# Attention and experts put into one block, and two weight splits moved from turns 6, 7 to turns 10, 11

## The chip, the cores and the metric

One core of a Trainium2 chip runs the whole program. The time is device microseconds of that core, from launch to end. The core has five engines with a queue each: PE (TensorE, matrix products), DVE (VectorE), ACT (ScalarE), POOL (GpSimd) and SP (SyncE, which here only issues DMAs). They meet in semaphores: an instruction may wait for a count and may raise one when it is done.

## The reference, cut to what matters

A vision layer on 64 images: patches to tokens, an attention among the heads of the tokens, and a layer of four experts of which each token uses one.

```python
tokens = einsum('npd,hd->nph', patches, W) + b            # 12544 tokens, 768 -> 192
h = tokens
h = h + attn(layernorm(h))     # 12 heads, differential: softmax(q1 k1) v - lambda * softmax(q2 k2) v
h = h + ffn(layernorm(h))      # gate: argmax over 4 experts, then one expert per token:
#   h1 = gelu(x @ w1[e] + b1[e]);  out = h1 @ w2[e] + b2[e]   (192 -> 768 -> 192)
```

In this kernel the attention's score tensor of a token is heads by heads (12 x 12, twice), so one tile of 128 tokens needs nothing of another tile.

## The kernel before, in words

The program has three stages, each a `nc.Block()` with a part for each engine: `prepare` (loads, folded gate weights), `attend` (patches, attention, gate, and the scatter of every token's row to the region of its expert in the tensor `rows` in device memory) and `experts` (36 tiles of 384 rows, each read back from `rows`, normalised, put through one expert and scattered to `out`). At the end of a Block every engine drains and they all meet in a barrier before the next Block begins. In the trace that carries the line of the `with` statement: L124 for `prepare`, L377 for `attend`, L874 for `experts`.

`attend` is a pipeline over turns. In turn t every engine does one step of several tiles: PE the patches of tile t, the transpose and the q, k, v products of tile t-3, the transposed sum of tile t-8 and the output product of tile t-9; DVE the product of q and k of tile t-4 (`at_qk_prod`, L568), its sum (L604), the residual row of tile t-10 (L575) and, for pairs of tiles, the steps of the softmax; POOL the product of weights and v of tile t-7 (`at_av_prod`, L739, in two pieces) and from turn 20 on the scatter of the tile t-20 (L753). There are 98 tiles. PE may write `at_p_k` (L469) only when DVE has read the one before it (L568), and may write `at_p_o` (L442) only when DVE has made the row before it (L575). The order within a turn is the order of the code, on each engine apart.

Beside that, DVE splits the first weight `w1` of each expert in two parts (L555 takes the upper bits, L558 the rest), and SP stores both (L387, L388). `SPLIT_IN` says in which turn each of the four experts is split; the split stands at the head of DVE's turn. There are two buffers for raw weights, so experts 2 and 3 are loaded only when the parts of 0 and 1 have been stored. SP goes through a fixed list: pads, stores and raw loads of the four experts, copies of the four `w2`, then the patches group by group (L230), each behind the matmuls that free its buffer. When DVE has made the tables of tiles (`table_done`), SP fills the ends of the regions with pads (L407) and loads the weights of the first two tiles' experts (L806, L812).

`experts` begins on SP with the rows of tiles 0 and 1 (L879, L880). DVE normalises the rows (L940, L944, L947), PE transposes them (L1007), DVE and ACT split them, PE does the up product (L1018) and the down product (L1031), POOL scatters the result (L926, three for each tile).

Of the kernel before, what the change touches and what calls it, by code (L numbers as in the profile page):

```python
# [26 lines left out]
I32 = mybir.dt.int32  # L27
ACT = mybir.ActivationFunctionType
# [7 lines left out]
D = 192  # L36
# [196 lines left out]
def attend(nc, sem, c, a, dram):  # L233
# [4 lines left out]
    SPLIT_IN = {4: (0, 1), 6: (2,), 7: (3,)}  # L238
# [13 lines left out]
    with ExitStack() as ctx:  # L252
# [124 lines left out]
        with nc.Block() as block:  # L377
            @block.sync
            def _(sp):

                sp.wait_ge(pad_set, 2)
                for t in range(SPARE):
                    sp.dma_start(dram["rows"][SPARE_ROW + t * TILE:SPARE_ROW + (t + 1) * TILE, :]
                                 .rearrange("(p i) d -> p i d", p=128), pad[:]).then_inc(padded, 16)
                for e in range(E):
                    sp.wait_ge(w_low, e + 1)
                    sp.dma_start(dram["w1_part"][e, :, 0], w1_high[e % 2][:]).then_inc(w_stored, 16)  # L387
                    sp.dma_start(dram["w1_part"][e, :, 1], c["w1"][e % 2][:]).then_inc(w_stored, 16)  # L388
                    if e + 2 < E:
                        sp.wait_ge(w_stored, 32 * (e + 1))  # L390
                        load_raw(sp, c, a, e % 2, e + 2)
                for e in range(E):
                    row = dram["w2"][e]
                    sp.dma_start(row[:, 0:KH * D].rearrange("p (k d) -> p k d", k=KH),
                                 a["w2"][e].rearrange("(k p) d -> p k d", k=KH)).then_inc(w2_stored, 16)
                    sp.dma_start(row[:, KH * D:KH * D + KH], a["b1T"][e]).then_inc(w2_stored, 16)
                    sp.dma_start(row[:, KH * D + KH:W2_ROW], a["b2"][e].partition_broadcast(128)).then_inc(w2_stored, 16)
                for g in range(2, GROUPS):
                    sp.wait_ge(patch_done, (g - 1) * GT)
                    load_patches(sp, c, a, g % 2, g * GTOK)  # L400

                sp.wait_ge(table_done, 3)
                for e in range(E):
                    row = sp.value_load(fill_i[0:1, e:e + 1], min_val=0, max_val=ALL_ROWS - TILE)
                    sp.dma_start(dram["rows"][bass.ds(row, TILE), :].rearrange("(p i) d -> p i d", p=128),  # L407
                                 pad[:]).then_inc(padded, 16)
                sp.wait_ge(w_stored, 32 * E)
                sp.wait_ge(w2_stored, 48 * E)  # L410
# [4 lines left out]
                sp.wait_ge(padded, 16 * (SPARE + E))  # L415

            @block.tensor
            def _(pe):
                def step(i, u):
                    t = At(i, u, PATCH_AT)  # L420
                    if t.there:
                        if t.slot == 0:
                            pe.wait_ge(x_loaded[t.half], t.i * (16 * KI) + 16 * KI)
                        wait(pe, mean_done, t.tile)
                        for k in range(KI):
                            nc.tensor.matmul(p_h[:, 0:DG], x_sb[t.half][:, k, t.slot * 128:(t.slot + 1) * 128],  # L426
                                             c["WT"][:, k, :], start=k == 0, stop=False)
                        mm = nc.tensor.matmul(p_h[:, 0:DG], c["one_row"][:], c["bias"][:], start=False, stop=True)
                        mm.then_inc(patch_done, 1)
                    t = At(i, u, NORM_AT)  # L430
                    if t.there:
                        pe.wait_ge(xn_done, t.tile + 1)
                        wait(pe, xt_copied, t.tile)
                        for k in range(ND):
                            mm = nc.tensor.transpose(p_xT[:, k, 0:128], xn[t.two][:, k * KD:(k + 1) * KD], c["ident"][:])  # L435
                        mm.then_inc(xt_done, 1)
                    t = At(i, u, OUT_AT)
                    if t.there:
                        pe.wait_ge(yt_copied, t.tile + 1)
                        wait(pe, h1_done, t.tile)  # L440
                        for k in range(2):
                            mm = nc.tensor.matmul(p_o[:, 0:DG], yT[:, k, :], c["WoT"][:, k, :],  # L442
                                                  start=k == 0, stop=k == 1)
                        mm.then_inc(out_done, 1)
                    t = At(i, u, PLACE_AT)
                    if t.there and t.last:

                        pe.wait_ge(chosen_done, t.group + 1)
# [668 lines left out]
```

## Time and profile before

| what | us |
|---|---|
| median of 3 runs | 1294.18 (1293.77 to 1300.01) |
| the profiled execution | 1295.7 |
| its span, first to last instruction | 1293.5 |
| mean granted TensorE clock | 0.970 |

The profile lists for each engine when it was busy and, ahead of an idle stretch, what ended it. Times of rows count from the first instruction of the span. An "SPq" or "POOLq" is the sequencer of an engine: its DMA issues, branches and drains, which are not counted as busy. A clock of 1.00 is 2.4 GHz, 0.50 is 1.2 GHz.

### The profile page before, as it was taken

The page shows a single profiled execution, that of the slowest core. Times are in us where ns is not written, and L with a number is a line of the kernel's source. Part 1 is how long each engine was busy: PE and PEld are TensorE (multiplying, and loading weights), DVE is VectorE, ACT ScalarE, POOL GpSimd, SP SyncE. Part 2 cuts the span into 40 slices and gives each one's busy share as a digit, 9 for nine tenths or more (in the row PEclk, how much of TensorE's full clock was granted, in tenths as well). Part 3 has the DMA queues.
Part 4 walks back from the last instruction along what each step waited for, and adds up shares of the span by engine and source line. Part 5 has one row for each costly group of instructions (what it writes and reads, how often), then busy time and mean ns, then how long its engine had stood idle before and what let it go on. Part 6 is the DMA issues. An engine that isn't in the chain of part 4 may idle for free. (4 is left out here: it accounts for less than half of the span.)

```text
span 1293.5 us, 22968 instructions
## 1 busy us (share of the span) xinstructions
PE 1194.3 (92%) x7336; PEld 1075.4 (83%) x7336; DVE 921.2 (71%) x1346; ACT 529.3 (41%) x1614; POOL 872.8 (67%) x849
## 2 busy tenths in 40 slices
PE   5879999999999999999999987159999999999996
PEld 4668888888888888888888876159999999999995
DVE  2699999999999999999999995134444444444441
ACT  0434445444544454444544442123433343334331
POOL 1166789889898998988889898524444445444542
PEclk9989999999999999999999998669999999999998
DMA  9584020220211202112020000448777777777770
GB/s 293 213 142 165 1 96 24 92 99 14 99 47 68 99 13 99 59 56 99 14 101 14 13 16 14 159 160 264 228 258 250 262 241 256 251 256 245 253 255 11
DMA packets 71998, 171.36 MB, mean 132 GB/s; under 512 B 23727, under 2 KB 45468, under 8 KB 67314
## 3 DMA queue, kind: packets, MB, share of 16 engines
q1 hardware_dynamic: 62034, 150.85, 35.9%
q0 software_dynamic: 9888, 19.54, 4.4%
q8 instruction: 42, 0.69, 0.2%
q14 instruction: 34, 0.28, 0.1%
HBM read 142.42 MB, written 31.68 MB: 135 GB/s over the span
## 5 line engine op out<-in xcount | busy, mean ns | idle before, releaser
L739 POOL TENSOR_TENSOR at_av_prod<-at_weight,at_qv 128x1536 f32<-128x1536 f32 x196 | 438.8, 2259 | 64.2 <-PE at_p_yT L481 63.0
L568 DVE TENSOR_TENSOR at_qk_prod<-at_qv,at_p_k 128x2304 f32<-128x2304 f32 x98 | 250.0, 2551 | 25.6 <-ACT at_qv L540 20.1
L604 DVE TENSOR_REDUCE at_score<-at_qk_prod 128x288 f32<-128x2304 f32 x98 | 249.3, 2544 | 0.1
L926 POOL DMA_INDIRECT out<-experts_y_out,experts_token x108 | 109.6, 1015 | 182.4 <-DVE experts_y_out L973 180.3
L992 ACT ACTIVATE experts_hT<-experts_p_he,w 128x384 f32<-128x384 f32 x216 | 125.7, 582 | 230.8 <-PE experts_p_he L1018 225.0
L426 PE MATMUL at_p_h<-WT,x_sb 128*128 128x196 f32 x1176 | 217.1, 335 | 2.9 <-ACT at_unread L521 2.2
L1031 PE MATMUL experts_p_oe<-w,experts_hT 128*128 128x192 f32 x1296 | 216.6, 326 | 0.0
L481 PE MATMUL at_p_yT<-ident,at_av_prod 128*128 128x128 f32 x1764 | 212.1, 275 | 3.4 <-POOL at_av_prod L739 3.4
L1031 PEld LDWEIGHTS experts_p_oe<-w,experts_hT 128*128 128x128 f32 x1296 | 209.8, 190 | 0.0
L481 PEld LDWEIGHTS at_p_yT<-ident,at_av_prod 128*128 128x128 f32 x1764 | 201.7, 142 | 6.0 <-POOL at_av_prod L739 3.8
L1018 PE MATMUL experts_p_he<-experts_xn_part,w_part 128*128 128x384 f32 x1080 | 200.3, 343 | 1.8 <-DVE experts_xn_part L961 1.8
L426 PEld LDWEIGHTS at_p_h<-WT,x_sb 128*128 128x128 f32 x1176 | 197.5, 194 | 4.1 <-ACT at_unread L521 3.3
L1018 PEld LDWEIGHTS experts_p_he<-experts_xn_part,w_part 128*128 128x128 f32 x1080 | 189.7, 190 | 2.2 <-issue 2.2
L464 PE MATMUL at_p_qv<-WqkvT,at_xT 96*128 96x384 f32 x392 | 148.7, 502 | 2.7 <-ACT at_xT L507 2.7
L973 DVE TENSOR_TENSOR experts_y_out<-experts_p_oe,experts_h1b 128x192 f32<-128x192 f32 x108 | 38.6, 357 | 128.3 <-PE experts_p_oe L1031 128.3
L753 POOL DMA_INDIRECT rows<-at_rows,at_slot x98 | 102.3, 1044 | 18.1 <-issue 11.9
L507 ACT COPY at_xT<-at_p_xT 96x256 f32<-96x256 f32 x98 | 36.0, 368 | 167.4 <-PE at_p_xT L435 167.4
L545 ACT COPY at_yT<-at_p_yT 128x256 f32<-128x256 f32 x98 | 36.5, 372 | 155.7 <-PE at_p_yT L481 155.7
L469 PEld LDWEIGHTS at_p_k<-WqkvT,at_xT 96*128 96x128 f32 x392 | 69.5, 191 | 34.9 <-DVE at_qk_prod L568 9.3
L464 PEld LDWEIGHTS at_p_qv<-WqkvT,at_xT 96*128 96x128 f32 x392 | 68.1, 190 | 36.3 <-ACT at_xT L507 4.3
L442 PE MATMUL at_p_o<-WoT,at_yT 128*128 128x196 f32 x392 | 84.4, 338 | 10.3 <-DVE at_rows L575 8.4
L947 DVE TENSOR_SCALAR experts_xn_e<-experts_x_in,experts_mv_e,experts_rstd_e 128x256 f32<-128x256 f32 x108 | 40.1, 427 | 68.1 <-POOL experts_rstd_e L909 68.1
(126 smaller groups left out, 1428.5 us busy)
## 6 DMA issues: line engine op xcount, KB each, us to landing
w_part<-w_part SPq DMA_DIRECT2D x36, 1536.0 KB, 6.6
x_sb<-xT SPq DMA_DIRECT2D x84, 448.0 KB, 6.2
w<-w_rows SPq DMA_DIRECT2D x36, 675.0 KB, 3.9
experts_x_in<-rows SPq DMA_DIRECT2D x36, 288.0 KB, 3.3
experts_x_in<-rows SPq DMA_DIRECT2D x36, 103.5 KB, 3.0
w_part<-at_w_high SPq DMA_DIRECT2D x4, 768.0 KB, 4.9
w_part<-w SPq DMA_DIRECT2D x4, 768.0 KB, 6.8
w_rows<-w SPq DMA_DIRECT2D x4, 576.0 KB, 13.8
```

What stands on the lines that cost most here:

```text
L426: nc.tensor.matmul(p_h[:, 0:DG], x_sb[t.half][:, k, t.slot * 128:(t.slot + 1) * 128], c["WT"][:, k, :], start=k == 0, stop=False)
L442: mm = nc.tensor.matmul(p_o[:, 0:DG], yT[:, k, :], c["WoT"][:, k, :], start=k == 0, stop=k == 1)
L464: nc.tensor.matmul(p_qv[:, 0:2 * D].rearrange("p (x f) -> p x f", x=2), xT[:, k, :], c["WqkvT"][:, k, :].rearrange("p (x f) -> p x f", x=3 ...
L481: mm = nc.tensor.matmul(p_yT[:, k, 0:128], av_prod[t.two][:, at:at + 128], c["ident"][:], is_transpose=True, start=n == 0, stop=n == piece ...
L568: nc.vector.tensor_tensor(qk_prod[:].rearrange("p (h k f) -> p h k f", h=HEADS, k=HEADS), q.broadcast_to([128, HEADS, HEADS, DV]), k.broad ...
L604: nc.vector.reduce_sum(score[t.parity][:, t.two * HEADS:(t.two + 1) * HEADS] .rearrange("p h k s -> p (h k s)"), qk_prod[:].rearrange("p ( ...
L739: last = nc.gpsimd.tensor_tensor(piece.rearrange("p (k h d) -> p k h d", k=HEADS, h=h1 - h0), w[:, :, h0:h1].broadcast_to(shape), v.unsque ...
L753: nc.gpsimd.indirect_dma_start(dram["rows"][0:ALL_ROWS, :], bass.IndirectOffsetOnAxis(ap=slot[t.half][:, t.slot:t.slot + 1], axis=0), rows ...
L926: nc.gpsimd.indirect_dma_start(out, bass.IndirectOffsetOnAxis(ap=token[u][:, i:i + 1], axis=0), y_out[u][:, i, :], None, bounds_check=N - ...
L992: nc.scalar.activation(hT[:, m, :], p_h[(KH * u + m) % 4][:, 0:TILE], ACT.Gelu, bias=b1[u][:, m:m + 1]).then_inc(gelu_done, 1)
L1018: mm = nc.tensor.matmul(p_h[(KH * u + m) % 4][:, 0:TILE], w1_part[u][:, wp, k, m * 128:(m + 1) * 128], xn_part[u][xp][:, k, :], start=n == ...
L1031: mm = nc.tensor.matmul(p_o[(SLOTS * u + i) % 2][:, 0:D], hT[:, k, i * 128:(i + 1) * 128], w2[u][:, k, :], start=k == 0, stop=k == KH - 1)
```

## The change

`attend` and `experts` are given the same Block, so each engine goes from its last instruction of `attend` to its first of `experts` with no drain and no barrier. POOL no longer waits for its scatters at the end of `attend`; SP waits for all 14 scatter semaphores, in the new place ahead of the first loads of rows. The weights of tile 1's expert are loaded behind the rows of tiles 0 and 1 and no longer ahead of them. The splits of experts 2 and 3 go from turns 6 and 7 to turns 10 and 11, and SP stores them behind the patches of group 2.

```diff
-    SPLIT_IN = {4: (0, 1), 6: (2,), 7: (3,)}
+    SPLIT_IN = {4: (0, 1), 10: (2,), 11: (3,)}
...
-        for e in range(E):
-            sp.wait_ge(w_low, e + 1)
-            sp.dma_start(dram["w1_part"][e, :, 0], w1_high[e % 2][:]).then_inc(w_stored, 16)
-            sp.dma_start(dram["w1_part"][e, :, 1], c["w1"][e % 2][:]).then_inc(w_stored, 16)
-            if e + 2 < E:
-                sp.wait_ge(w_stored, 32 * (e + 1))
-                load_raw(sp, c, a, e % 2, e + 2)
+        def store_part(e):
+            sp.wait_ge(w_low, e + 1)
+            sp.dma_start(dram["w1_part"][e, :, 0], w1_high[e % 2][:]).then_inc(w_stored, 16)
+            sp.dma_start(dram["w1_part"][e, :, 1], c["w1"][e % 2][:]).then_inc(w_stored, 16)
+
+        for e in range(2):
+            store_part(e)
+            sp.wait_ge(w_stored, 32 * (e + 1))
+            load_raw(sp, c, a, e, e + 2)
...
         for g in range(2, GROUPS):
             sp.wait_ge(patch_done, (g - 1) * GT)
             load_patches(sp, c, a, g % 2, g * GTOK)
+            if g == 2:
+                for e in range(2, E):
+                    store_part(e)
...
-        for j in range(2):
-            expert = expert_of(sp, c, j)
-            load_part(sp, c, dram, j, expert)
-            load_w2(sp, c, dram, j, expert)
+        expert = expert_of(sp, c, 0)
+        load_part(sp, c, dram, 0, expert)
+        load_w2(sp, c, dram, 0, expert)
         sp.wait_ge(padded, 16 * (SPARE + E))
...
         loop(pool, step)
-        for u in range(STEPS):
-            pool.wait_ge(scattered[u], 16 * (GROUPS // 2))
+    return scattered
...
+        for done in scattered:
+            sp.wait_ge(done, 16 * (GROUPS // 2))
         for j in range(2):
             load_rows(j, first_row_of(sp, c, j))
+        expert = expert_of(sp, c, 1)
+        load_part(sp, c, dram, 1, expert)
+        load_w2(sp, c, dram, 1, expert)
...
-    for phase in (lambda sem: prepare(nc, sem, c, a, passed), lambda sem: attend(nc, sem, c, a, dram),
-                  lambda sem: experts(nc, sem, c, a, dram, out, passed)):
-        with ExitStack() as stack:
-            phase(in_phase(stack))
+    with ExitStack() as stack:
+        prepare(nc, in_phase(stack), c, a, passed)
+    with ExitStack() as stack:
+        with nc.Block() as block:
+            scattered = attend(nc, block, in_phase(stack), c, a, dram)
+            experts(nc, block, in_phase(stack), c, a, dram, out, passed, scattered)
```

On DVE, before, from the end of turn 5 to the head of turn 7 (`at_w_high` and `w_0`, `w_1` are the split; the steps between belong to turn 6):

```order
L616 TENSOR_TENSOR at_score<-at_score,at_p_e 128x576
L555 TENSOR_SCALAR at_w_high<-w_0 128x1536
L558 TENSOR_TENSOR w_0<-w_0,at_w_high 128x1536
L568 TENSOR_TENSOR at_qk_prod<-at_qv,at_p_k 128x2304
L580 TENSOR_REDUCE at_p_e<-at_score 128x48
L585 RECIPROCAL at_p_e<-at_p_e 128x48
L590 TENSOR_SCALAR at_p_e<-at_p_e,neg_lambda 128x24
L597 TENSOR_TENSOR at_prob<-at_score,at_p_e 128x576
L604 TENSOR_REDUCE at_score<-at_qk_prod 128x288
L555 TENSOR_SCALAR at_w_high<-w_1 128x1536
L558 TENSOR_TENSOR w_1<-w_1,at_w_high 128x1536
L568 TENSOR_TENSOR at_qk_prod<-at_qv,at_p_k 128x2304
```

On DVE, now, the same two splits, from the end of turn 9 to the head of turn 11:

```order
L619 TENSOR_TENSOR at_score<-at_score,at_p_e 128x576
L558 TENSOR_SCALAR at_w_high<-w_0 128x1536
L561 TENSOR_TENSOR w_0<-w_0,at_w_high 128x1536
L571 TENSOR_TENSOR at_qk_prod<-at_qv,at_p_k 128x2304
L578 TENSOR_TENSOR at_rows<-at_p_o,at_h_sb 128x196
L583 TENSOR_REDUCE at_p_e<-at_score 128x48
L588 RECIPROCAL at_p_e<-at_p_e 128x48
L593 TENSOR_SCALAR at_p_e<-at_p_e,neg_lambda 128x24
L600 TENSOR_TENSOR at_prob<-at_score,at_p_e 128x576
L607 TENSOR_REDUCE at_score<-at_qk_prod 128x288
L558 TENSOR_SCALAR at_w_high<-w_1 128x1536
L561 TENSOR_TENSOR w_1<-w_1,at_w_high 128x1536
```

The split still stands ahead of the product of q and k of its turn; in turns 10 and 11 the row of `at_rows` stands behind that product as well.

On SP, before, at the end of `attend` and the beginning of `experts` (`w_part`, `w_0` and `w_1` are the weights of the first tiles, `experts_x_in` their rows):

```order
L806 DMA w_part<-w_part 128x3072
L812 ISA
L812 DMA w_0<-w_rows 128x1350
L794 TENSOR_LOAD expert_i
L794 ISA x2
L806 ISA
L806 DMA w_part<-w_part 128x3072
L812 ISA
L812 DMA w_1<-w_rows 128x1350
L377 UNCONDITIONAL_BRANCH
L875 UNCONDITIONAL_BRANCH
L790 TENSOR_LOAD row_i
```

On SP, now, from the first weight load to the rows of tile 0:

```order
L809 DMA w_part<-w_part 128x3072
L815 ISA
L815 DMA w_0<-w_rows 128x1350
L877 UNCONDITIONAL_BRANCH
L793 TENSOR_LOAD row_i
L793 ISA x2
L881 ISA
L881 DMA experts_x_in<-rows 128x3x192
L882 ISA
L882 DMA experts_x_in<-rows 128x3x69
```

The weights of tile 1 have gone from ahead of the rows to behind them, and the branch out of the Block (L377 before) is gone.

## Rows read from the trace of the kernel before

**Rows 1.** Busy time by stretch of the span: us, engines, clock, DMA share, GB/s.

```profile
69.32:79.56 10.24, 6.16 (x18) 5.55 (x18) 10.14 (x6) 1.60 (x3) 6.92 (x5) 0.50 0.81 217
...
200.00:400.00 200.00, 198.87 (x1262) 169.16 (x1261) 188.87 (x199) 96.75 (x352) 178.65 (x155) 1.00 0.19 69
```

**Rows 2.** PE by time, turns 6 to 10: start, us, what, idle before.

```profile
61.08 0.92 PE L469 MATMUL at_p_k<-WqkvT,at_xT 96*128 96x192 f32 x4 [1.53 <-DVE at_qk_prod L568]
...
73.40 1.65 PE L469 MATMUL at_p_k<-WqkvT,at_xT 96*128 96x192 f32 x4 [6.52 <-DVE at_qk_prod L568]
74.84 4.13 PE L426 MATMUL at_p_h<-WT,x_sb 128*128 128x196 f32 x12
...
79.73 0.42 PE L435 MATMUL at_p_xT<-ident,at_xn 128*96 128x128 f32 x2
...
95.00 0.83 PE L442 MATMUL at_p_o<-WoT,at_yT 128*128 128x196 f32 x4
```

**Rows 3.** DVE by time, splits in turns 6 and 7, and turn 10.

```profile
55.81 0.95 DVE L555 TENSOR_SCALAR at_w_high<-w 128x1536 int32<-128x1536 int32 x1
56.80 1.76 DVE L558 TENSOR_TENSOR w<-w,at_w_high 128x1536 f32<-128x1536 f32 x1
...
65.65 2.20 DVE L555 TENSOR_SCALAR at_w_high<-w 128x1536 int32<-128x1536 int32 x1
67.88 3.00 DVE L558 TENSOR_TENSOR w<-w,at_w_high 128x1536 f32<-128x1536 f32 x1
...
91.47 2.55 DVE L568 TENSOR_TENSOR at_qk_prod<-at_qv,at_p_k 128x2304 f32<-128x2304 f32 x1
93.93 0.35 DVE L575 TENSOR_TENSOR at_rows<-at_p_o,at_h_sb 128x196 f32<-128x196 f32 x1
```

**Rows 4.** POOL by time, the two products in turns 7 and 10.

```profile
64.09 5.17 POOL L739 TENSOR_TENSOR at_av_prod<-at_weight,at_qv 128x1536 f32<-128x1536 f32 x2
...
92.37 4.47 POOL L739 TENSOR_TENSOR at_av_prod<-at_weight,at_qv 128x1536 f32<-128x1536 f32 x2 [1.75 <-PE at_p_yT L481]
```

**Rows 5.** Line L739 on POOL: duration ns min/median/max, then ACT's `at_xn` in turn 8.

```profile
L739 POOL TENSOR_TENSOR at_av_prod<-at_weight,at_qv x196: 1557/2604/2960, 64.1 to 808.8; 128x1536 f32<-128x1536 f32 x98, 128x768 f32<-128x768 f32 x98
...
78.14 0.53 ACT L501 ACTIVATE at_xn<-at_h_sb,at_shift,at_rstd 128x192 f32<-128x192 f32 x1
```

**Rows 6.** Lines of the Block ends and of the scatters, on POOL: ns min/median/max.

```profile
L124 POOLq DRAIN  x1: 414/414/414, 2.2 to 2.2; - x1
...
L377 POOLq DRAIN  x1: 8067/8067/8067, 835.9 to 835.9; - x1
...
L874 POOLq DRAIN  x1: 8883/8883/8883, 1284.4 to 1284.4; - x1
...
L753 POOL DMA_INDIRECT rows<-at_rows,at_slot x98: 956/1066/1248, 173.0 to 830.6; - x98
...
L926 POOL DMA_INDIRECT out<-experts_y_out,experts_token x108: 966/971/1119, 868.6 to 1282.1; - x108
```

**Rows 7.** SP and DVE by time around the end of `attend`.

```profile
832.06 0.36 SPq L812 DMA_DIRECT2D w<-w_rows  x1
...
833.75 0.51 SPq L812 DMA_DIRECT2D w<-w_rows  x1
...
844.97 0.69 SPq L879 DMA_DIRECT2D experts_x_in<-rows  x1
845.84 0.57 SPq L880 DMA_DIRECT2D experts_x_in<-rows  x1
...
849.34 0.88 DVE L940 BATCH_NORM_STATS2 experts_stats_e<-experts_x_in 128x6 f32<-128x192 f32 x3 [23.59 <-DMA experts_x_in<-rows]
```

**Rows 8.** DMA issues of tile 0's and tile 1's `w2`, of tile 0's rows: us to landing.

```profile
w<-w_rows SPq DMA_DIRECT2D x1, 675.0 KB, 9.6
...
w<-w_rows SPq DMA_DIRECT2D x1, 675.0 KB, 13.2
...
experts_x_in<-rows SPq DMA_DIRECT2D x1, 103.5 KB, 3.5
```

More of the change, by code:

```diff
@@ L230, in load_patches, with attend @@
         sp.dma_start(c["x_sb"][half][:, k, :], a["xT"][k, :, bass.ds(row, GTOK)]).then_inc(c["x_loaded"][half], 16)
-def attend(nc, sem, c, a, dram):
+def attend(nc, block, sem, c, a, dram):
     PATCH_AT = 0
-    SPLIT_IN = {4: (0, 1), 6: (2,), 7: (3,)}
+    SPLIT_IN = {4: (0, 1), 10: (2,), 11: (3,)}
     STD_AT = 1
@@ L812, in load_w2, with experts @@
     sp.dma_start(c["w2"][u][:], dram["w2"][bass.ds(expert, 1)].rearrange("o p f -> (o p) f")).then_inc(c["w2_loaded"][u], 16)
-def experts(nc, sem, c, a, dram, out, passed):
+def experts(nc, block, sem, c, a, dram, out, passed, scattered):
     with ExitStack() as ctx:
@@ new lines, in _, with copy_upper, step @@
+        @block.scalar
+        def _(act):
+            def copy_upper(j, u):
+                act.wait_ge(x_masked, ND * (j + 1))
+                nc.scalar.copy(xn_part[u][0][:, 0, :], x_upper[:, 0, :]).then_inc(x_high, 1)
+                nc.scalar.copy(xn_part[u][0][0:KB, 1, :], x_upper[0:KB, 1, :]).then_inc(x_high, 1)
+            def step(j, u):
+                for m in range(KH):
+                    act.wait_ge(up_done, KH * j + m + 1)
+                    if m == 0:
+                        act.wait_ge(w2_loaded[u], round_of(j, u, WL))
+                    nc.scalar.activation(hT[:, m, :], p_h[(KH * u + m) % 4][:, 0:TILE], ACT.Gelu,
+                                         bias=b1[u][:, m:m + 1]).then_inc(gelu_done, 1)
+                if later(j):
+                    copy_upper(j + 1, 1 - u)
+            copy_upper(0, 0)
+            loop(act, step)
@@ new lines, in _, with transposes, step @@
+        @block.tensor
+        def _(pe):
+            def transposes(j, u):
+                pe.wait_ge(xn_done, SLOTS * (j + 1))
+                wait(pe, x_low, ND * j)
+                for k in range(ND):
+                    for i in range(SLOTS):
+                        mm = nc.tensor.transpose(p_t[k][:, i * 128:(i + 1) * 128], xn[u][:, i, k * 128:(k + 1) * 128],
+                                                 c["ident"][:])
+                    mm.then_inc(t_done, 1)
+            def step(j, u):
+                pe.wait_ge(part_loaded[u], round_of(j, u, WL))
+                pe.wait_ge(x_high, 2 * (j + 1))
+                pe.wait_ge(x_low, ND * (j + 1))
+                for m in range(KH):
+                    wait(pe, gelu_done, KH * j + m - 3)
+                    for n, (wp, k, xp) in enumerate(UP_JOBS):
+                        mm = nc.tensor.matmul(p_h[(KH * u + m) % 4][:, 0:TILE],
+                                              w1_part[u][:, wp, k, m * 128:(m + 1) * 128], xn_part[u][xp][:, k, :],
+                                              start=n == 0, stop=n == len(UP_JOBS) - 1)
+                    mm.then_inc(up_done, 1)
+                if later(j):
+                    transposes(j + 1, 1 - u)
+                pe.wait_ge(w2_loaded[u], round_of(j, u, WL))
+                pe.wait_ge(gelu_done, KH * j + KH - 2)
+                for i in range(SLOTS):
+                    wait(pe, y_done, SLOTS * j + i - 1)
+                    for k in range(KH):
+                        if i == 0 and k == KH - 2:
+                            pe.wait_ge(gelu_done, KH * (j + 1))
+                        mm = nc.tensor.matmul(p_o[(SLOTS * u + i) % 2][:, 0:D], hT[:, k, i * 128:(i + 1) * 128],
+                                              w2[u][:, k, :], start=k == 0, stop=k == KH - 1)
+                    mm.then_inc(down_done, 1)
+            transposes(0, 0)
+            loop(pe, step)
```

953 lines of the change are left out of this document (450 added, 503 removed).

## The prediction

> **What bounds the kernel now.** I read the busy time by stretch first, then PE, DVE and POOL in order of time through the first turns, and then the hand-over between the two large stages. In steady `attend` PE is busy 198.87 of 200 us [rows 1], so there every us that PE waits is lost and nothing off PE counts. PE is not the bound in two places. One is the start of the pipeline: in turn 6 PE stands 1.53 us and in turn 7 6.52 us, both times until DVE's `at_qk_prod` [rows 2], which starts only behind a split of the first weight [rows 3]. The other is the end of `attend`: DVE stands 23.59 us until the rows of tile 0 have landed [rows 7], and within this stand POOL's drain at the end of the Block takes 8.07 us, from 835.9 on [rows 6].
>
> The sum is made against the profiled execution, 1295.7 us (span 1293.5). The median of the runs shown, 1294.18, is 1.5 below it; the forecast is the median plus the sum of the changes.
>
> **Splits taken out of turns 6 and 7.** The split in turn 6 costs 0.95 + 1.76 = 2.7 us of DVE, the one in turn 7 2.20 + 3.00 = 5.2 [rows 3]. PE's waits for `at_qk_prod` are 1.53 + 6.52 = 8.05 [rows 2], so nearly all 7.9 us lie on the path; I count 7.8. After the long wait the clock stands at 0.50, from 69.32 to 79.56 [rows 1]: the patches' matmuls take 4.13 us, and the transpose of turn 8 starts at 79.73 [rows 2], though its input `at_xn` was ready at 78.14 + 0.53 = 78.67 [rows 5]. So the low clock costs another 1.0. What is late next is this same softmax chain, which begins as much earlier too. Removed: 8.8 us.
>
> **Splits put into turns 10 and 11.** Here POOL works on its products 4.47 us of each turn [rows 4]. In turn 7 they met: POOL's first piece ran from 64.09, DVE's L555, begun at 65.65, took 2.20 us for 0.95, POOL's two pieces together 5.17 for 4.47, and L558 took 3.00 for 1.76 [rows 3, 4]. So one stands while the other runs a whole instruction. The pieces of L739 take 2.96 and 1.56 us [rows 5]. In turn 10 DVE comes to its head at 91.47 [rows 3] and POOL to its product at 92.37 [rows 4]: L555 is through by 92.4, L558 waits for the first piece until 92.37 + 2.96 = 95.33 and ends at 97.09, 5.6 us late. For turn 11 I take the price of turn 7, 5.2. Queued behind the split on DVE are `at_qk_prod`, the row of `at_rows` and the softmax; PE's `at_p_o` waits for that row, which in turn 10 is done at 93.93 + 0.35 = 94.28, and starts at 95.00 [rows 2, 3]. So 0.7 us is hidden, once, since DVE has hardly any idle time in which to catch up. Added to PE: 5.6 + 5.2 - 0.7 = 10.1, and a stretch of low clock behind such waits as before, 1.0: 11.1 us. Net of the two moves: +2.3.
>
> Bounds: if the two engines never meet, 2 x 2.7 - 0.7 = 4.7 is added, without a low clock; net -4.1. If POOL is ahead both times and DVE waits for both pieces, each split costs 0.95 + 1.76 + 2.96 + 1.56 = 7.2, together 13.7, and if the low clock is paid in full once (half of the 4.13 of the patches and of the 1.65 of `at_p_k` [rows 2], which run at half the clock, is 2.9) 2.9 more; net 13.7 + 2.9 - 8.8 = +7.8. The value taken is nearest to the rows of turn 7, where two such engines did meet. The Trainium skill (SBUF — State Buffer, "SBUF: two separate sides") says that DVE and GpSimd share a pair of ports as an exclusive lock, held for the whole instruction by whichever starts first. By this rule turn 10 is decided by which engine comes first, and rows 3 and 4 put 0.9 us between them; the trace of turn 7 agrees with the rule.
>
> **SP's new order in the first 100 us** costs nothing. The `w2` copies come earlier, the stores of experts 2 and 3 are queued behind group 2's patches, and nobody needs these until the end of `attend`. Behind them in SP's queue stand group 3's patches, whose own wait is for the end of turn 13, later than turn 11's split. Were the cover gone, PE would stand at turn 21, ten turns later.
>
> **The hand-over.** Before: rows of tile 0 issued at 844.97 and 845.84, landed 3.5 us after the second, at 849.3 [rows 7, 8]. Tile 1's `w2`, issued at 833.75, landed 13.2 us later, at 847.0, and the rows behind it in the same queue 2.3 us after that [rows 7, 8]. Now: the drain is gone. It began at 835.9, when POOL's wait for the last scatter was over, so SP's new wait ends there; from the drain's end at 835.9 + 8.07 = 844.0 to the first rows at 844.97 SP needs 1.0 us (table load, registers), so the rows are issued at 836.9 and 837.8. But tile 0's weights, issued at 832.06, land 9.6 us later, at 841.7 [rows 7, 8], and the rows are behind them in the queue: 841.7 + 2.3 = 844.0. Gain 849.3 - 844.0 = 5.3 us, not the 8.07 of the drain. It is at most 8.5 (3.5 us from the second issue, as if the queue were clear: 841.3, which gains 8.0, and with SP's first wait a little shorter 8.5), at least 4, if the rows need half as long again as 2.3 us behind the weights. Tile 1's weights now come behind the rows. They took 847.0 - 841.7 = 5.3 us behind tile 0's, so they land near 850, and all of tile 0 (normalising, transposes, both products) goes ahead of them: hidden. If that cover were gone, it would cost at most these 5.3.
>
> **The drain at the end.** This speaks against the change. POOL's drain took 0.41 us where nothing had been scattered, 8.07 after the 98 scatters of L753 and 8.88 after the 108 of L926 [rows 6]. (8.88 - 8.07) / 10 = 0.081 us for each, and 0.081 x 98 = 7.9 leaves 0.1 to 0.2. So the length goes with the number of indirect DMAs since the last drain. In one Block there are 206: 0.15 + 0.081 x 206 = 16.8 us at the end of the program, where nothing hides it, 8.0 more than now. Bounds: 0 (the price is flat, or old entries are cleared on the way) to 8.0. I take 8.0, because the line through the two rows with scatters ends at 0.15 for none, near the third row.
>
> **Sum:** 2.3 - 5.3 + 8.0 = +5.0 us, 1300.7 for the profiled execution, and 1294.2 + 5.0 = 1299.2 for the median. About 0.5%, 6.5 us, is what a measurement of this kernel can tell from no change, so this counts as no change, on the slow side.
>
> **Rivals.**
> - The drain's price is flat. For it: only two rows with scatters, 8.07 and 8.88, are not far apart. Against it: they differ just as 98 and 108 do. 2.3 - 5.3 = -3.0: 1291.2. The Trainium skill (VectorE: DVE Perf Modes, "The DRAIN you can't avoid") has the DRAINs of the preamble and postamble constant, about 12 ns on all five engines; that speaks for a flat price, but rows 6 show 8067 and 8883 ns on POOL, and the measurement decides.
> - Slower: DVE and POOL meet worse. Without the low clock in turn 8 DVE comes later against PE and POOL than in the rows, and falls behind both pieces in turns 10 and 11: 13.7 + 1.0 - 8.8 = +5.9 in place of +2.3. It decides from the point where DVE reaches a split after POOL has begun, which is 0.9 us later than rows 3 and 4 have it in turn 10. With the drain: 5.9 - 5.3 + 8.0 = +8.6: 1302.8.
> - The splits are mostly hidden (4.7 - 8.8 = -4.1), because DVE falls into POOL's pause. Against it: POOL's pause lies at the end of a turn and the split at its head. With the longer drain -1.4: 1292.8; with a flat drain -9.4: 1284.8.
> - The rows still wait for more than the scatters, so the change does not do what it says: the drain at 835.9 is the only thing between the last scatter and the barrier, and it is taken out, so I give this nothing of its own.
>
> **How the numbers follow.** Forecast 0.50, flat drain 0.18, the worse meeting 0.20, hidden splits 0.09, hidden and flat 0.03. The forecast has some 2 us to either side of its own, from how the granted clock falls in the thin turns at both ends of `attend`. Over +6.5: a fifth of the forecast (0.10), most of the worse meeting (0.16), together 0.26. Under -6.5: the last case and a tail of the flat drain, 0.07. The rest, 0.67, is within 0.5%. The range goes from 1290, which takes in the flat drain's 1291.2, to 1303, which takes in the 1302.8.
>
> **What would show it.** POOL's last drain at 16.8 us (8.9 if flat), and none between the stages. No wait of PE for `at_qk_prod` of 6.5 us in turn 7; two waits of PE for `at_rows` of some 4 to 6 us in turns 10 and 11, with L558 stretched to 3 us and more; a steady turn from turn 12 on that starts some 2 us later than before. Rows of tile 0 landing 8 us behind the last scatter and not 13.4. The forecast is wrong if the last drain is below 10 us, or if PE starts its `at_p_o` of turn 12 earlier than before.

## The result and the profile after

The changed kernel takes 1290.12 us in the median (1286.48 to 1290.61, 8 runs), against 1295.11 (1293.57 to 1300.01, 8 runs) for the kernel before beside it: a ratio of 0.9948, 95% interval 0.9931 to 0.9966. By the ratio that is 6.7 us less (4.4 to 8.9). The forecast was 1299.2. The prediction was on the wrong side of no change. The profiled execution of after is its fastest, 1286.48 us with a span of 1284.7; so its rows lie 3.6 us below the median.

The table follows both kernels' profiled executions through the same events (times from the start of the span). "Turn n" is the start of PE's patches of that turn.

| event | before | after | lead of after |
|---|---|---|---|
| turn 5 | 48.46 | 46.90 | 1.6 |
| turn 9 | 84.62 | 76.14 | 8.5 |
| turn 13 | 114.63 | 110.20 | 4.4 |
| last scatter of `attend` issued | 830.60 | 826.29 | 4.3 |
| DVE's first statistics of tile 0's rows | 849.34 | 838.50 | 10.8 |
| end of the last down product | 1280.87 | 1271.58 | 9.3 |
| span | 1293.5 | 1284.7 | 8.8 |

Of the 4.4 us at turn 13, 1.6 were there at turn 5, ahead of every split that was moved; that is a difference of these two executions and not of the change (turn 5 starts at 46.89 in e4, which has the kernel before's splits, and at 48.53 in e5, which has the changed kernel's). So after wins twice: 2.9 us from turn 5 to turn 13, and 6.5 at the hand-over. It gives 1.5 back in `experts` and 0.5 at the end.

The 1.5 us are one wait of PE, which the profile before does not have. PE of after, then POOL of after and of before at the same scatter, the 114th indirect DMA (98 of `attend` and the 16th of `experts`):

```profile
925.44 0.87 PE L1014 MATMUL experts_p_te<-ident,experts_xn_e 128*128 128x128 f32 x6 [1.44 <-DVE experts_xn_e L954]
...
918.27 1.09 POOL L933 DMA_INDIRECT out<-experts_y_out,experts_token  x1 [5.25 <-issue]
```

```profile
927.12 1.09 POOL L926 DMA_INDIRECT out<-experts_y_out,experts_token  x1 [3.10 <-DVE experts_y_out L973]
```

The changed kernel starts this scatter 2.99 us behind the end of the row that it scatters, where 0.89 is usual, so POOL is 2.1 us late with the next tile. PE's wait follows from that: it waits for DVE's `experts_xn_e`, and DVE for POOL's `experts_rstd_e`, which stands behind the scatters in POOL's queue. All nine profiled executions without POOL's drain between the stages (after twice, e1, e3, e4, e5, e7, e8, e9) have this at the 114th, a stand of 5.1 to 5.3 us, and a wait of PE behind it, 1.4 to 1.5 us (0.4 in e1); the three with that drain (before and e2 twice) have neither. The section on the drain comes back to the number 114.

The end of the program comes next, since it carried the forecast. Lines of the Block's end on POOL, duration in ns as min/median/max, then start; it answers to L377 and L874 in [rows 6]:

```profile
L1089 POOLq DRAIN  x1: 9301/9301/9301, 1275.2 to 1275.2; - x1
```

There is one drain where there were two, and it is 9.30 us long: 0.42 more than before's last, not 16.8 us.

DVE of after in turns 10 and 11 by time (start, us, what), against [rows 3]:

```profile
82.32 0.95 DVE L558 TENSOR_SCALAR at_w_high<-w 128x1536 int32<-128x1536 int32 x1
83.31 1.76 DVE L561 TENSOR_TENSOR w<-w,at_w_high 128x1536 f32<-128x1536 f32 x1
84.98 2.55 DVE L571 TENSOR_TENSOR at_qk_prod<-at_qv,at_p_k 128x2304 f32<-128x2304 f32 x1
...
92.43 0.95 DVE L558 TENSOR_SCALAR at_w_high<-w 128x1536 int32<-128x1536 int32 x1
93.41 1.76 DVE L561 TENSOR_TENSOR w<-w,at_w_high 128x1536 f32<-128x1536 f32 x1
```

POOL of after in the same turns, against [rows 4], and then PE's waits there, against [rows 2]:

```profile
83.89 5.51 POOL L742 TENSOR_TENSOR at_av_prod<-at_weight,at_qv 128x1536 f32<-128x1536 f32 x2 [1.74 <-PE at_p_yT L484]
...
94.59 4.91 POOL L742 TENSOR_TENSOR at_av_prod<-at_weight,at_qv 128x1536 f32<-128x1536 f32 x2 [3.80 <-PE at_p_yT L484]
```

```profile
64.25 0.92 PE L472 MATMUL at_p_k<-WqkvT,at_xT 96*128 96x192 f32 x4 [0.73 <-DVE at_qk_prod L571]
...
69.58 0.42 PE L438 MATMUL at_p_xT<-ident,at_xn 128*96 128x128 f32 x2 [1.89 <-ACT at_xn L504]
...
87.95 0.90 PE L445 MATMUL at_p_o<-WoT,at_yT 128*128 128x196 f32 x4 [1.27 <-DVE at_rows L578]
...
98.05 0.90 PE L445 MATMUL at_p_o<-WoT,at_yT 128*128 128x196 f32 x4 [0.74 <-DVE at_rows L578]
```

Both splits take their plain 0.95 + 1.76 us. Here DVE is the first of the two and POOL pays: 5.51 and 4.91 us for its usual 4.47. PE's wait of turn 7 is down from 6.52 to 0.73, and the two new waits are 1.27 and 0.74, not 4 to 6. In turn 8 PE now waits 1.89 us for ACT's `at_xn`, and the granted clock is at 0.50 (1.2 GHz) from 72 to 75 us, behind that wait.

The hand-over on SP of after, and the instruction of DVE that it releases, against [rows 7]:

```profile
827.73 0.36 SPq L815 DMA_DIRECT2D w<-w_rows  x1
833.67 0.68 SPq L881 DMA_DIRECT2D experts_x_in<-rows  x1
834.53 0.57 SPq L882 DMA_DIRECT2D experts_x_in<-rows  x1
...
838.82 0.33 SPq L815 DMA_DIRECT2D w<-w_rows  x1
```

```profile
838.50 0.88 DVE L947 BATCH_NORM_STATS2 experts_stats_e<-experts_x_in 128x6 f32<-128x192 f32 x3 [17.07 <-DMA experts_x_in<-rows]
```

From the last scatter's issue to DVE's statistics it is now 838.50 - 826.29 = 12.21 us, and was 849.34 - 830.60 = 18.74. The second part of the rows is issued 8.24 us behind the last scatter's issue (834.53), where it was 15.24 (845.84); from there to the statistics it takes 4.0 us, where it was 3.5.

### The profile page after: what moved, and what is told of

It reads as the page before. It is cut to its first block, busy times and chain, and to the rows that moved or that the text cites. A ratio compares the mean times of both kernels' runs of the same rounds, so it can differ in the third digit from the quotient of the medians.

```text
span 1284.7 us, 22956 instructions
## 1 busy us (share of the span) xinstructions
PE 1191.9 (93%) x7336; PEld 1072.8 (84%) x7336; DVE 919.9 (72%) x1346; ACT 530.1 (41%) x1614; POOL 873.1 (68%) x849
## 4 chain that ended last, share of the span: by engine, by line
PE 82%; DVE 8%; POOL 3%; issue 2%; DMA 1%; ACT 0%; SPq 0%; DVEq 0%; POOLq 0%; ACTq 0%
PE experts_p_oe L1038 16%; PE experts_p_he L1025 14%; PE at_p_h L429 13%; PE at_p_yT L484 12%; PE at_p_qv L467 9%; PE at_p_o L445 5%; PE at_p_k L472 4%; PE at_p_h L431 3%; DVE at_score L607 3%; DVE at_qk_prod L571 3%; PE at_p_xT L438 2%; PE experts_p_te L1014 2%; POOL at_av_prod L742 1%; POOL rows L756 1%; DVE at_p_e L613 1%
## 5 line engine op out<-in xcount | busy, mean ns | idle before, releaser
L429 PE MATMUL at_p_h<-WT,x_sb 128*128 128x196 f32 x1176 | 213.7, 332 | 2.9 <-ACT at_unread L524 2.2
L429 PEld LDWEIGHTS at_p_h<-WT,x_sb 128*128 128x128 f32 x1176 | 194.1, 192 | 3.8 <-ACT at_unread L524 3.1
```

## The experiments

Each is compared with runs of the kernel before on the same chip (medians 1294.68, 1295.25 and 1294.90 in the three sets). The last three columns are us of each run's profiled execution: the start of turn 13, the time from the last scatter's issue to DVE's statistics, the length of the last drain.

| run | median us | ratio to before (95%) | turn 13 | scatter to statistics | last drain |
|---|---|---|---|---|---|
| after | 1290.12 | 0.9948 (0.9931 to 0.9966) | 110.20 | 12.21 | 9.30 |
| e1_block_only | 1289.26 | 0.9963 (0.9951 to 0.9975) | 112.40 | 12.35 | 9.30 |
| e2_splits_only | 1294.68 | 0.9993 (0.9980 to 1.0007) | 114.24 | 18.74 | 8.88 |
| e4_no_first_drain | 1295.75 | 1.0012 (0.9996 to 1.0028) | 112.68 | 17.89 | 9.30 |
| e3_weights_first | 1293.98 | 0.9984 (0.9967 to 1.0001) | 110.05 | 17.44 | 9.30 |
| e5_no_last_drain | 1280.66 | 0.9876 (0.9854 to 0.9897) | 111.82 | 12.11 | none |
| e7_splits_in_tail | 1284.93 | 0.9921 (0.9903 to 0.9938) | 105.46 | 12.66 | 9.30 |
| e8_both | 1276.84 | 0.9859 (0.9838 to 0.9880) | 106.08 | 13.08 | none |
| e9_splits_mid_turn | 1302.51 | 1.0055 (1.0037 to 1.0073) | 125.86 | 12.32 | 9.30 |
| a2_after_again | 1288.12, one run | | 109.74 | 12.00 | 9.30 |
| e2b_splits_only_again | 1291.19, one run | | 110.04 | 18.84 | 8.88 |

### The two halves of the change apart

The changed kernel with the splits where they were:

```diff
-    SPLIT_IN = {4: (0, 1), 10: (2,), 11: (3,)}
+    SPLIT_IN = {4: (0, 1), 6: (2,), 7: (3,)}
```

> The changed kernel with the splits of experts 2 and 3 back in turns 6 and 7; one Block and the new order of SP stay. Theory A (moving the splits gained, as the two traces read: PE's turn 12 begins 4.4 us earlier): this run loses those 4 to 5 us, about 1294 to 1295, and keeps the 6.5 us of the hand-over less whatever the last drain has grown. Theory B (my prediction: the move costs 2.3 us and the gain is all hand-over): this run is 2 to 3 us faster than the changed kernel, 1287 to 1288. PE's wait for at_qk_prod in turn 7 is back at 6.5 us in both.

And the kernel before with only the splits (and SP's stores that belong to them) moved:

```diff
-    SPLIT_IN = {4: (0, 1), 6: (2,), 7: (3,)}
+    SPLIT_IN = {4: (0, 1), 10: (2,), 11: (3,)}
...
```

> The kernel before with the two splits in turns 10 and 11, stored behind group 2's patches; two Blocks, the old order of the first weight loads. Theory A: 4 to 5 us faster than before, 1290 to 1291, with L558 at 1.76 us both times (DVE reaches its split ahead of POOL's product). Theory B: 2.3 us slower, 1297, with L558 at 3 us or more.

The one Block carries the gain, 0.9963 alone. The splits alone are worth 0.9993, whose interval holds 1. Of the two theories on record for e1, neither gave the time: 1289.26 lies between 1287 to 1288 and 1294 to 1295. By the ratios the moved splits are worth 1.9 us (after beside e1) and 0.9 (e2 beside before); by the medians it is -0.9 and 0.0, so nothing that can be told from none. The trace of e2 shows why it can be so little: DVE, then POOL, then PE in turn 10.

```profile
82.41 3.66 DVE L560 TENSOR_SCALAR at_w_high<-w 128x1536 int32<-128x1536 int32 x1
86.10 3.00 DVE L563 TENSOR_TENSOR w<-w,at_w_high 128x1536 f32<-128x1536 f32 x1
```

```profile
82.30 5.18 POOL L744 TENSOR_TENSOR at_av_prod<-at_weight,at_qv 128x1536 f32<-128x1536 f32 x2 [1.75 <-PE at_p_yT L486]
```

```profile
91.98 1.65 PE L447 MATMUL at_p_o<-WoT,at_yT 128*128 128x196 f32 x4 [6.89 <-DVE at_rows L580]
```

Here POOL began at 82.30 and DVE at 82.41, 0.11 us behind, and DVE stood through POOL's pieces: 6.7 us for 2.7, and PE waited 6.89. This is the meeting that the prediction priced (5.6 us late in turn 10, 7.2 for the whole split at most). In after DVE began at 82.32 and POOL only at 83.89. The Trainium skill (SBUF — State Buffer, "SBUF: two separate sides") says that, of GpSimd and some of DVE's instructions, whichever starts first holds the shared pair of ports for its whole instruction. The rows agree piece by piece: 82.30 + 2.96 = 85.26 is the end of POOL's first piece, and 0.95 more is 86.2, where L560 ends (82.41 + 3.66 = 86.07).

To see whether the order is fixed by the code, both kernels were profiled once more.

> The changed kernel once more, for its trace. Theory (who comes first at a split, DVE or POOL, is settled anew in each execution by less than a us): the splits of turns 10 and 11 take 0.95 + 1.76 us again or one of them up to 3.66 + 3.00, with turn 13 between 110 and 114.6; the hand-over (last scatter's issue to DVE's first statistics of the rows, 12.21 us) and the last drain (9.30 us) repeat within 0.5 us. Rival (the first turns are the same in each execution): every row of the first turns repeats within 0.1 us.

> The kernel before with the two splits in turns 10 and 11, once more, for its trace. Theory (an order settled anew in each execution): the split of turn 10 need not take the 3.66 + 3.00 us of the first look; turn 13 anywhere from 110 to 114.6. Rival (the order of code in this kernel makes them meet each time): 3.66 + 3.00 us again, turn 13 at 114.2 within 0.3.

The changed kernel repeated its own rows: it was 0.45 us earlier at turn 9 as a whole, but turns 9 to 13 took 34.05 us again. The other, e2, did not: the same kernel, another execution, DVE in turn 10.

```profile
82.16 0.95 DVE L560 TENSOR_SCALAR at_w_high<-w 128x1536 int32<-128x1536 int32 x1
83.14 1.76 DVE L563 TENSOR_TENSOR w<-w,at_w_high 128x1536 f32<-128x1536 f32 x1
```

Its POOL piece began at 83.72, and turn 13 at 110.04 instead of 114.24, 4.2 us earlier. So the order is not fixed by the code. DVE reached the split at nearly the same time in both (82.41 and 82.16); it is POOL that moved, by 1.42 us, and POOL waits there for PE's `at_p_yT`. PE in turn 8, in the second execution of e2 and then in the first:

```profile
73.02 3.12 PE L486 MATMUL at_p_yT<-ident,at_av_prod 128*128 128x128 f32 x18
```

```profile
72.59 2.13 PE L486 MATMUL at_p_yT<-ident,at_av_prod 128*128 128x128 f32 x18
```

In the second execution the clock stood at 0.50 from 72 to 75 us, PE was later, POOL with it, and DVE came first. In the first the clock stayed at 1.00, PE and POOL were earlier, and POOL met the split. The two executions of after, e3 and e5 have the spell at 0.50 too, and in all four POOL starts 1.6 us behind DVE and the split takes its plain 0.95 + 1.76. Five executions with the spell and one without are few, but the chain can be followed row by row: the spell costs 1.7 us from turn 5 to 9 (29.24 for 27.58) and saves 5.6 from turn 9 to 13 (34.07 for 39.68).

The times fit two outcomes: 4 of e2's 12 lie between 1290.86 and 1291.65, the others between 1293.24 and 1298.35. They are no proof, as the kernel before, whose splits stay in turns 6 and 7, spreads as widely (1293.23 to 1302.02). That the slower executions of after (up to 1290.61) are such meetings is not shown; no profile of one was taken.

### The split set into the middle of POOL's product

In the changed kernel the loop with the two split instructions is moved behind `at_qk_prod`:

```diff
-                for e in SPLIT_IN.get(u, ()) if isinstance(i, int) and i == 0 else ():
...
+                for e in SPLIT_IN.get(u, ()) if isinstance(i, int) and i == 0 else ():
```

> The changed kernel, but in turns 10 and 11 DVE does its split behind the product of q and k and not ahead of it, so that it falls in the middle of POOL's product of that turn. Theory (a split costs its 2.7 us where DVE reaches it ahead of POOL's piece, and up to 5.2 us where POOL is inside a piece): both splits come out stretched, the subtraction at about 3 us in place of 1.76, PE starts turn 13 some 2 to 5 us later than the 110.20 of the changed kernel, and the time is 1292 to 1295. Rival (the place within the turn doesn't matter, since DVE catches up): turn 13 within 1 us of 110.2 and the time within 1.5 us of the changed kernel's 1290.1.

Measured 1302.51, 12 us over after, where 1292 to 1295 was expected; turn 13 starts 15.7 us later, where 2 to 5 was expected. DVE in turn 10, then PE's waits in turns 10 and 11:

```profile
91.01 2.79 DVE L570 TENSOR_SCALAR at_w_high<-w 128x1536 int32<-128x1536 int32 x1
93.84 3.00 DVE L573 TENSOR_TENSOR w<-w,at_w_high 128x1536 f32<-128x1536 f32 x1
```

```profile
97.25 1.65 PE L445 MATMUL at_p_o<-WoT,at_yT 128*128 128x196 f32 x4 [4.43 <-DVE at_rows L578]
...
111.79 1.65 PE L445 MATMUL at_p_o<-WoT,at_yT 128*128 128x196 f32 x4 [4.50 <-DVE at_rows L578]
```

The split of turn 11 takes 2.86 + 3.00 us. The stretching is as expected. The price is larger for two reasons: the edit moved the splits of turn 4 as well, which made turn 9 6.2 us late (82.30 against 76.14) before either of these splits; and from turn 9 to 13 it takes 43.6 us against 34.1, 9.5 more. DVE's four split instructions took 11.65 us (2.79 + 3.00 + 2.86 + 3.00) for 5.42, which is 6.2 more. On PE the same 9.5 us show as 8.93 us of waits for `at_rows` where after has 2.01, which is 6.9 more, and as 2.6 us of slower work behind them: the granted clock is 0.50 from 96 to 100 and from 110 to 114 us, and `at_p_o` takes 1.65 us in place of 0.83 [rows 2]. Because the edit moved all four splits, only the 9.5 us are the price of the place within turns 10 and 11.

### What the drain costs

Nothing of the reference is computed here: Blocks in which POOL issues a number of indirect DMAs and waits for them, each followed by its drain. The first has counts from 0 to 300, the second looks for the bound.

```python
COUNTS = (109, 111, 113, 115, 117, 119, 121, 125, 215, 250)
...
nc.gpsimd.indirect_dma_start(out, bass.IndirectOffsetOnAxis(ap=token[:, t % COLS:t % COLS + 1], axis=0), y[:], None)
...
```

> Computes nothing: ten Blocks one after the other in which POOL issues 0, 1, 10, 49, 98, 108, 130, 160, 206 and 300 indirect DMAs of 128 rows of 192 numbers to out, waits for all, and drains at the Block's end. If the drain goes with the number since the last drain: 0.15 + 0.081 n, so 0.2, 0.2, 1.0, 4.1, 8.1, 8.9, 10.7, 13.1, 16.8 and 24.5 us. If there is a bound between 108 and 206 (changed kernel: 9.3 us, that is 113 by the line): on the line up to 108, and 9.3 us for all above. If flat: 8 to 9 us wherever there is one DMA or more.

> No part of the reference is computed: ten Blocks in which POOL issues 109, 111, 113, 115, 117, 119, 121, 125, 215 and 250 indirect DMAs of 128 rows and waits for all, each followed by the drain at its end. Theory (the drain costs 0.081 us for each indirect DMA still on POOL's books, and the books are cleared by about 100 at once when they are full, somewhere above 108): up to a bound between 109 and 129 the drain goes on at 0.081 us each (8.9 us at 109), behind it it falls to 1.5 to 2.5 us; 215 gives about 9.4 and 250 about 4 us. Rival (no clearing by a full book, but by the age of the entries): drains that do not fall at one count, and that vary without a step.

The drains behind 49, 98, 160, 206 and 300 indirect DMAs (the first kernel), then behind 109, 113, 115, 215 and 250 (the second):

```profile
L122 POOLq DRAIN  x1: 4052/4052/4052, 86.3 to 86.3; - x1
...
L122 POOLq DRAIN  x1: 8041/8041/8041, 216.5 to 216.5; - x1
...
L122 POOLq DRAIN  x1: 4942/4942/4942, 746.8 to 746.8; - x1
...
L122 POOLq DRAIN  x1: 8694/8694/8694, 1014.8 to 1014.8; - x1
...
L122 POOLq DRAIN  x1: 8208/8208/8208, 1405.1 to 1405.1; - x1
```

```profile
L122 POOLq DRAIN  x1: 8955/8955/8955, 142.7 to 142.7; - x1
...
L122 POOLq DRAIN  x1: 9270/9270/9270, 449.2 to 449.2; - x1
L122 POOLq DRAIN  x1: 1262/1262/1262, 606.4 to 606.4; - x1
...
L122 POOLq DRAIN  x1: 1267/1267/1267, 1510.4 to 1510.4; - x1
L122 POOLq DRAIN  x1: 4121/4121/4121, 1830.9 to 1830.9; - x1
```

Up to 113 the prediction's line holds: 0.081 us for each. Behind that the first kernel met none of its theories (130 DMAs gave 2.49 us, where the line has 10.7 and a bound 9.3), and the second met the fall but not the 9.4 us expected for 215. Between 113 and 115 the drain falls from 9.27 to 1.26, and 115 and 215 cost the same. All these lie on one rule: at the 114th or 115th entry 101 old ones are dropped, and again 100 or 101 DMAs later (115 and 215 leave 14, 250 leaves 49, 206 leaves 105, 300 leaves 99 or 100). The rule is inferred from the lengths; no run shows what holds the entries. In these two kernels POOL does not stand longer ahead of the 114th (0.30 us, as ahead of the others), and the longest of the 1395 indirect DMAs of the second took 1.14 us. In the full kernels it does stand there, 2.1 us longer than with a drain between the stages. The count is the same, 114, so the clearing is the likely cause, but what POOL does in this time is not shown.

In after the drain of 9.30 us answers to 113 entries where this rule gives 105 for 206, so only 93 were dropped there. All seven profiled executions that scatter 206 times without a drain on the way, and then drain, have 9.30 us; why it is not 8.69 is open.

### Which part of the one Block pays

The kernel before without POOL's drain at the end of `attend`, barrier and order of loads kept:

```diff
-        with nc.Block() as block:
+        with nc.Block(no_gpsimd_drain=True) as block:
```

> The kernel before, but POOL doesn't drain at the end of the attention's Block; the barrier and all orders stay. If the hand-over is priced by the drain alone, the rows land 8 us earlier: 1287. If the rows stand in SP's queue behind tile 1's weights (landed at 847.0), they land at about 849 as before and the gain is 0 to 1 us: 1294 to 1295. For the last drain: if its length goes with all indirect DMAs since the last drain (0.081 us each), it is 16.8 us here; if it is bounded or flat, 8.9 to 9.3 as in the changed kernel.

The changed kernel with tile 1's weights ahead of the rows again:

```diff
-            expert = expert_of(sp, c, 0)
-            load_part(sp, c, dram, 0, expert)
-            load_w2(sp, c, dram, 0, expert)
+            for j in range(2):
+                expert = expert_of(sp, c, j)
+                load_part(sp, c, dram, j, expert)
+                load_w2(sp, c, dram, j, expert)
```

> The changed kernel, but SP loads the weights of tile 1 (as well as tile 0) ahead of its wait for the scatters, as the kernel before did. Theory Q (queue): the rows stand behind 4.4 MB of weights in SP's queue, land some 17 to 18 us after the last scatter's issue (18.7 before, 12.2 in the changed kernel, 17.9 with the drain alone taken out), and the time is 5 us over the changed kernel: 1294 to 1295. Theory D (the drain was the price): the rows land 12 to 13 us after the last scatter and the time is the changed kernel's 1290.

Neither gains what after does: 1.0012 and 0.9984, both with 1 in the interval. SP and DVE of e4, then of e3:

```profile
831.74 0.53 SPq L812 DMA_DIRECT2D w<-w_rows  x1
836.55 0.68 SPq L879 DMA_DIRECT2D experts_x_in<-rows  x1
```

```profile
846.47 0.88 DVE L940 BATCH_NORM_STATS2 experts_stats_e<-experts_x_in 128x6 f32<-128x192 f32 x3 [22.74 <-DMA experts_x_in<-rows]
```

```profile
829.24 0.55 SPq L816 DMA_DIRECT2D w<-w_rows  x1
832.55 0.68 SPq L882 DMA_DIRECT2D experts_x_in<-rows  x1
```

```profile
843.54 0.88 DVE L945 BATCH_NORM_STATS2 experts_stats_e<-experts_x_in 128x6 f32<-128x192 f32 x3 [22.38 <-DMA experts_x_in<-rows]
```

With both sets of weights in the queue the rows need 9.9 us from issue (836.55) to statistics in e4 and 11.0 in e3, against 4.8 in after (833.67 to 838.50). So the 8.07 us drain was nearly all hidden behind tile 1's weights: taking it out alone gives 18.74 - 17.89 = 0.85 us. Once it and the barrier are gone, the order of the weights gives 17.44 - 12.21 = 5.2 us. The order alone, with the drain kept, was not run. By the rows of before it could give little: the rows of tile 0 were issued only at 844.97, behind the drain, and landed 3.3 and 3.5 us after their issues, where the medians of all tiles are 3.3 and 3.0; so the estimate is 0.5 us at most. Then the gain of 6.5 needs both edits, and each uncovers the other.

### The last drain taken out, and the splits in the tail

The changed kernel without POOL's drain at the end of the program:

```diff
-            with nc.Block() as block:
+            with nc.Block(no_gpsimd_drain=True) as block:
```

> The changed kernel with POOL not draining at the end of its one Block (it still waits for all its scatters to have landed). The last drain of 9.3 us stands at the end of the span with nothing beside it: if it is part of the time, 1281 (9 us under the changed kernel). If something else must wait for the same thing behind the span, the span is 9 us shorter and the time stays 1290.

The changed kernel with the splits of experts 2 and 3 in turn 108, where all the products of q and k are past:

```diff
-    SPLIT_IN = {4: (0, 1), 10: (2,), 11: (3,)}
+    SPLIT_IN = {4: (0, 1), 108: (2, 3)}
...
-                if g == 2:
-                    for e in range(2, E):
-                        store_part(e)
+            for e in range(2, E):
+                store_part(e)
...
-                for e in SPLIT_IN.get(u, ()) if isinstance(i, int) and i == 0 else ():
+                for e in SPLIT_IN.get(i * STEPS + u, ()):
```

> The changed kernel with the splits of experts 2 and 3 in turn 108, where DVE has 5.3 us without work, stored behind the last patches. Theory A (the splits cost PE 4 us and more wherever they stand in the first turns): PE's turn 13 begins near 106 us (110.2 in the changed kernel, 112.4 to 114.6 with the splits in turns 6 and 7) and the time is 4 to 7 us under the changed kernel, 1283 to 1286, if POOL's scatters aren't held up in the tail. Theory B (what a split costs early comes back as fewer waits later): 1289 to 1290.

Both edits together:

> The two before together: splits in turn 108 and no last drain. If both gain alone and don't share anything, the gains add: about 1276 (1290 - 9 - 5).

The last drain is wholly exposed, as expected: the span ends 3.8 us behind the last down product (1275.07 to 1278.89), and 13.2 behind it in after; the median falls by 9.5 us to 1280.66. The splits in the tail of e7, DVE by time:

```profile
804.83 0.36 DVE L577 TENSOR_TENSOR at_rows<-at_p_o,at_h_sb 128x196 f32<-128x196 f32 x1 [2.99 <-PE at_p_o L444]
805.11 1.07 DVE L557 TENSOR_SCALAR at_w_high<-w 128x1536 int32<-128x1536 int32 x1
806.22 1.76 DVE L560 TENSOR_TENSOR w<-w,at_w_high 128x1536 f32<-128x1536 f32 x1
807.89 0.95 DVE L557 TENSOR_SCALAR at_w_high<-w 128x1536 int32<-128x1536 int32 x1
808.88 1.76 DVE L560 TENSOR_TENSOR w<-w,at_w_high 128x1536 f32<-128x1536 f32 x1
812.96 0.19 DVE L632 TENSOR_REDUCE at_p_e<-at_gate_sb 128x7 f32<-128x28 f32 x1 [2.32 <-POOL at_gate_sb L770]
```

They fall into idle time of DVE: it still waits 2.32 us behind them. But they are not free. Turn 13 starts at 105.46, 4.7 us before after's, and only 2.4 of that is left at the last scatter (823.92 against 826.29). POOL of e7 beside these splits, then the second of these instructions in after:

```profile
807.31 1.65 POOL L755 DMA_INDIRECT rows<-at_rows,at_slot  x1 [0.30 <-issue]
808.98 1.73 POOL L712 TENSOR_SCALAR at_veps_h<-at_squares_h 128x7 f32<-128x7 f32 x1
```

```profile
812.82 0.23 POOL L713 TENSOR_SCALAR at_veps_h<-at_squares_h 128x7 f32<-128x7 f32 x1
```

The scatter takes 1.65 us for 0.96, the one ahead of it 1.28 for 0.96, and the small instruction 1.73 for 0.23: POOL loses 2.5 us beside the splits, and every scatter behind stands in its queue. So here, too, the splits meet POOL, and half of what they gave is lost; the condition of the expectation (POOL's scatters not held up in the tail) did not hold, though the time came out in its range.

Together the two edits give 1276.84 us, ratio 0.9859 (0.9838 to 0.9880), near the 1276 that adding both gains gave. The 4 times lie within 0.6 us, but e7, with the same splits, has 6 within 3.9, so these four do not show that the spread is gone.

## Why the prediction was wrong

**The step that failed: the drain at the end, +8.0 us; measured +0.42.** That is 7.6 of the 11.7 us between the forecast of +5.0 and the measured -6.7. The 0.081 us for each indirect DMA was right, and so was the count of 206. What failed was to carry the line from 98 and 108 on to 206. It breaks behind 113, five past the last row [rows 6]. The prediction had that case as its lower bound ("old entries are cleared on the way"), and took the upper one since the line ends near the third row. That row speaks for the slope, not for how far it goes. Both of the signs that it named for being wrong came: a last drain below 10 us, and `at_p_o` of turn 12 earlier than before (105.57 against 110.00).

**Splits taken out, -8.8: over-priced.** From turn 5 to turn 9 before takes 36.16 us and after 29.24, so they gave 6.9. That turn 9 starts 8.5 us earlier is near the forecast by luck, since 1.6 of it was there at turn 5. PE's waits for `at_qk_prod` did fall as forecast, by 8.05 - 0.73 = 7.3. But something else is late next: PE waits 1.89 us for ACT's `at_xn` in turn 8, and the clock falls to 0.50 there as it did before, so the 1.0 us of clock was not won back. Only the first execution of e2, in which it did not fall, gives 36.16 - 27.58 = 8.6.

**Splits put in, +11.1: mis-sized for this execution.** From turn 9 to 13 after takes 34.06 us where four steady turns are 30.01: +4.05. This is near the bound "never meet" (4.7), but not for its reason: PE waits only 2.01 us, and the other 2.04 go to slower work behind the first wait, where the clock is at 0.50 from 90 to 92 us; that bound had no low clock. e2 with one meeting takes 39.68: +9.7. The price of a meeting was right in size: by the prediction's terms a split of 6.7 us, one of 2.7, less the 0.7 hidden, and 1.0 for the clock make 9.7. The parts differ, as PE waits 7.3 us and loses 2.4 by slower work. That they meet twice was a bet on 0.9 us of distance between rows 3 and 4, and taking the splits out of turns 6 and 7 changed that distance. The net of the move was forecast at +2.3. Against the 66.17 us of before from turn 5 to 13 the traces give -2.9 where the split comes first (after, its second execution, e3, e5 and the second of e2, all within 0.1 us) and +1.1 where it meets POOL in turn 10 (the first of e2).

**The hand-over, -5.3; measured -6.5.** Tile 0's `w2` landed 9.6 us behind its issue (827.73 to 837.29), as in [rows 8]; the rows landed 1.2 us behind it and not 2.3. The reason was right in the main, as e4 and e3 show: the rows' place in SP's queue decides, not the drain's 8.07 us. In after itself the queue is nearly clear, with 4.0 us from the second issue to the statistics. Tile 1's weights landed at 847.78 and PE used them from 859.86 on without a wait: hidden, as forecast.

**Left out: 1.5 us in `experts`.** The sum had nothing for the stand of POOL ahead of the 114th indirect DMA.

**Sum.** For the two profiled executions: -1.56 ahead of turn 5, -2.87 for the splits, +0.12 from turn 13 to the last scatter, -6.53 at the hand-over, +1.55 in `experts` and +0.5 at the end (0.4 of it the drain) make -8.8, the difference of the spans. For the kernels, with the splits anywhere from -2.9 to +1.1, it is -7.5 to -3.5, and the ratio says -6.7. With the drain's term alone put right the prediction would have been 2.3 - 5.3 + 0.4 = -2.6, 1291.6 us, on the right side. Of the rivals the flat drain (1291.2) came nearest to the time. By the change, -6.7, the last one (splits hidden and drain flat, -9.4) is nearest, and it is also nearest to what the rows of after show, though the drain isn't flat. The meeting that the slower rival feared came once, in turn 10 of e2's first execution.

## What to carry to other kernels

A price that grows with a count may be carried only as far as its rows reach; behind them it is two cases, not a value and a tail. Where two engines meet at something within a us or two of each other, price both outcomes: a spell of low clock two turns earlier is enough to turn the order. Moving such work to where its own engine is idle is not enough either; the other engine has to be idle too, which in e7 it was not. Where a lead is read at one event, part of it may be older than the change: compare the events ahead of it too. And when a stall is removed, look at what stands in the same queue behind it: the drain hid behind a neighbour's weights, and taking it out alone gained nothing that shows.

## What the hardware showed that was not expected

- POOL's drain at a Block's end costs about 0.1 us and 0.081 us for each indirect DMA since the last one, but with about 100 entries dropped at once when there are some 114: 9.27 us behind 113, 1.26 behind 115, 1.27 behind 215. With 206 in a full kernel it is 9.30.
- In a full kernel without a drain on the way, POOL starts the 114th indirect DMA 2.1 us late, and PE waits up to 1.5 us for the next tile. With a drain between the stages neither is there.
- At the end of the program this drain is wholly exposed, 9.30 us of 1290, though every scatter has been waited for by then; without it the median is 9.5 us less.
- One kernel, two executions, and DVE's split takes 2.7 or 6.7 us: POOL begins its product 1.6 us behind it or 0.1 us ahead of it, as PE's clock was or was not at 0.50 two turns before.
- DVE's `at_qk_prod` ran at its 2.55 us (84.98) while POOL's product was under way (83.89 to 89.40): only some of DVE's instructions wait for POOL.
